# Attention on one core: Q's write issued ahead of the broadcast reads of the inverse sums

**Profile.** One profiled execution on the slowest core, in us unless ns is written; L12 is line 12 of the kernel. 1 busy time (PEld: TensorE's weight loads), 2 busy tenths in 40 slices (PEclk: granted clock), 3 DMA queues, 4 the chain that ended last, 5 costly groups with the idle time before them and its releaser, 6 DMA issues.

```text
span 2224.9 us, 48753 instructions
## 1 busy us (share of the span) xinstructions
PE 1832.0 (82%) x15898; PEld 1347.1 (61%) x15898; DVE 1226.0 (55%) x3686; ACT 909.1 (41%) x1862; POOL 946.0 (43%) x921
## 2 busy tenths in 40 slices
PE   6948888888889854439998295999999899999997
PEld 5945555566656534427776294766666666666665
DVE  4866778788888743325554632445444554544442
ACT  4534555555555532113332112444444444433342
POOL 3841333343433330002222002566666666666655
PEclk9977999999999975559999555999999999999999
DMA  5614445555545521110000003233333333333312
GB/s 162 210 31 94 111 114 126 116 123 118 120 113 125 118 56 34 46 45 22 29 29 30 9 2 132 82 106 87 90 103 89 87 87 99 92 85 88 85 26 28
DMA packets 211857, 186.32 MB, mean 84 GB/s; under 512 B 157136, under 2 KB 192464, under 8 KB 205648
## 3 DMA queue, kind: packets, MB, share of 16 engines
q1 hardware_dynamic: 184912, 141.12, 23.4%
q0 software_dynamic: 26880, 44.36, 9.3%
HBM read 134.51 MB, written 50.44 MB: 83 GB/s over the span
## 4 chain that ended last, share of the span: by engine, by line
issue 32%; SPq 17%; POOL 16%; DMA 15%; PE 10%; DVE 4%; PEld 4%; ACT 1%; POOLq 1%; DVEq 0%; PEldq 0%; ACTq 0%
SPq L416 13%; POOL arena L573 6%; DMA q_halves<-arena 4%; DMA score_table<-arena 4%; DMA out<-hidden,arena 4%; POOL arena L599 4%; PEld psum L1486 4%; PE psum L1522 3%; POOL out L608 3%; SPq L455 3%; PE psum L1539 1%; POOL hidden L508 1%; POOL arena L513 1%; DVE arena L981 1%; PE psum L1396 1%
## 5 line engine op out<-in xcount | busy, mean ns | idle before, releaser
L573 POOL TENSOR_TENSOR arena<-arena 128x376 f16<-128x376 f32 x320 | 350.7, 1186 | 578.0 <-ACT arena L644 561.9
L1522 PE MATMUL psum<-arena,hidden 128*128 128x376 f16 x3072 | 502.7, 323 | 42.5 <-DVE arena L1191 36.4
L1522 PEld LDWEIGHTS psum<-arena,hidden 128*128 128x128 f16 x3072 | 296.4, 98 | 244.7 <-DVE arena L1191 53.2
L644 ACT ACTIVATE arena<-arena 128x376 f16<-128x376 f32 (+5 forms) x610 | 287.5, 474 | 59.5 <-DVE arena L1191 53.6
L981 DVE CUSTOM_DVE_ANT_0 arena<-psum,constants 128x188 f32<-128x188 f32 x768 | 228.7, 347 | 148.5 <-PE psum L1256 147.2
L1191 DVE SCALAR_TENSOR_TENSOR arena<-psum,arena 128x376 f32<-128x376 f32 x256 | 140.2, 548 | 281.8 <-ACT arena L821 186.0
L821 ACT ACTIVATE arena<-psum 128x376 f32<-128x376 f32 x256 | 124.0, 484 | 400.5 <-PE psum L1522 381.5
L644 ACT ACTIVATE arena<-psum 128x188 f32<-128x188 f32 (+8 forms) x467 | 174.1, 400 | 267.9 <-PE psum L1408 46.4
L1539 PE MATMUL psum<-hidden,arena 128*128 128x256 f16 (+1 forms) x2304 | 256.7, 273 | 15.0 <-POOL arena L573 15.0
L1539 PEld LDWEIGHTS psum<-hidden,arena 128*128 128x128 f16 (+1 forms) x2304 | 229.0, 103 | 39.6 <-POOL arena L573 18.1
L693 ACT ACTIVATE arena<-psum 128x564 f32<-128x564 f32 x256 | 164.1, 641 | 134.0 <-PE psum L1270 132.4
(11 more groups left out here) (153 smaller groups left out, 2966.7 us busy)
## 6 DMA issues: line engine op xcount, KB each, us to landing
arena<-q_halves SPq DMA_DIRECT2D x384, 47.0 KB, 2.2
arena<-k_halves SPq DMA_DIRECT2D x384, 47.0 KB, 2.2
arena<-e_g SPq DMA_DIRECT2D x16, 1024.0 KB
arena<-e_u SPq DMA_DIRECT2D x16, 1024.0 KB
arena<-e_d SPq DMA_DIRECT2D x16, 1024.0 KB
arena<-x_t SPq DMA_DIRECT2D x32, 376.0 KB, 3.4
weighed<-arena POOLq DMA_DIRECT2D x32, 376.0 KB, 3.9
token_table<-arena SPq DMA_DIRECT2D x8, 799.0 KB
```

The lines of the kernel that those rows point to most:

```text
L573: nc.gpsimd.tensor_tensor(dst, f, hi, ALU.subtract).then_inc(ready, 1)
L644: return nc.scalar.activation(dst, src, ACT.Copy, scale=scale)
L1522: last = mm(bank[2 * (s % 2) + i][:, 0:CHUNK], w_, a, start=n == 0, stop=n == 5)
```

**Starting point.**

| what | value |
| --- | --- |
| time, median of 3 runs | 2225.61 us (2225.08 to 2228.68) |
| the profiled execution's own time | 2226.74 us |
| its span in the profile | 2224.9 us |
| TensorE, busy in the span | 1832.0 us (82%) |
| VectorE | 1226.0 us (55%) |
| ScalarE | 909.1 us (41%) |
| GpSimd | 946.0 us (43%) |
| TensorE, busy from 490 to 570 us (attention) | 71.21 of 80 us, granted clock 0.98 |
| VectorE, busy from 490 to 570 us | 64.54 of 80 us |
| DMA, share from 490 to 570 us | 0.51 |

**Task.**

```python
def _L0_attn_ref(x, W_q, W_k, W_v, W_o, W_down_kv, W_up_k, W_up_v):   # x = layernorm(h)
    q = x @ W_q
    latent_kv = (x @ W_k + x @ W_v) @ W_down_kv
    k_rec, v_rec = heads(latent_kv @ W_up_k), heads(latent_kv @ W_up_v)   # 16 heads of 16
    scores = einsum('bhqd,bhkd->bhqk', heads(q), k_rec) / sqrt(256) * decay
    attn = softmax(scores, axis=-1)
    return einsum('bhqk,bhkd->bhqd', attn, v_rec).transpose(...) @ W_o
h = h + _L0_attn_ref(_layernorm(h), ...)
```

**Patch.** One line of the sync queue's program moves up: the wait for Q's low half and Q's write now come before the wait for the inverse sums' write and the four broadcast reads. K's write stays at the end of the body.

```diff
@@ -445,6 +445,7 @@
                     sp.dma_start(r_dram[:, :].rearrange("h (q n) -> (h q) n", q=4), RS[0:64, :]).then_inc(rs_out, 16)
                 if valid(b + 1):
                     read(KD, None, k_dram, b + 1, (0, 0, 1), 1 - par, st_in)
+                write(q_dram, b + 3, QS, ql_ready, q_out)
                 if valid(c):
                     sp.wait_ge(rs_out, 16 * c + 16)
                     hold(sp)
@@ -454,7 +455,6 @@
                     for g in range(4):
                         sp.dma_start(RD[64 * (g % 2):64 * (g % 2) + 64, g // 2 * S:(g // 2 + 1) * S],
                                      heads[g].unsqueeze(1).broadcast_to((4, HD, S))).then_inc(rd_in, 16)
-                write(q_dram, b + 3, QS, ql_ready, q_out)
                 write(k_dram, b + 3, KS2, kl_ready, k_out)
             batches(sp, spread_halves)
             meet(sp)
```

**Predicted.** The prediction took the sync queue's loop, waiting for Q's write to land, to bound attention. Ending TensorE's 1.34 us wait in about 27 batches saves 36 us: 2225.6 - 36 = 2189 us, range 2174 to 2208.

**After the run.** Faster: a run takes 1.6% less time than it did.

The kernel after takes 2189.0 us (median of 4 runs, 2188.07 to 2193.2); the ratio to the kernel before is 0.9844, with a 95% interval of 0.9818 to 0.9869, so it is some 1.6% faster.

What follows compares the result with a forecast made beforehand.

Steps and rivals of the forecast that it cites:

- That the queue bounds attention, and TensorE waits for K's read: Attention: the sync queue's loop makes a batch about 19.6 us; TensorE waits for K's read 32.1 us in 24 times.
- That Q's low half is ready two microseconds early: Attention: GpSimd makes Q's low half by 519.27, two microseconds before the queue reaches the broadcast reads at 521.57.
- That the queue's loop alone falls to 17.0 us, but the batch only to 18.3: Attention: issuing Q's write 2.6 us earlier shrinks the queue's loop, but only TensorE's wait of 1.34 us a batch ends.
- The sum of 27 x 1.34 = 36 us: Attention: about 27 batches each lose TensorE's 1.34 us wait for K's read, so 2225.6 - 36 = 2189.
- That the division could take over: Attention: broadcast reads now follow Q's write, so the division and output projection's low half may wait, making the gain smaller.
- the way to slower: Attention: Q's write waits for GpSimd, holding the broadcast reads; late division stalls TensorE 0.5 us more a batch, 2240 us; slower 0.04.
- this ring: Attention, K's write moved too: K's low half, K's write, broadcast reads, division, its product's low half, output projection; expected 2230 to 2265 us.

**Why the prediction was right.**

It gave 2189 us with a range of 2174 to 2208, and the kernel took 2189.0. The mechanism held; that the number is met to the microsecond is partly luck, as the sum below shows.

**The main cause.** Before, the sync queue issued Q's write last but one and then stood still for about 2.4 us a batch until it had landed, and this queue's loop of 19.66 us set the batch: from 250 to 730 us the chain of work ran through its small reads for 49.9%, the flight of Q's write for 19.0% and the broadcast reads for 10.0%. With the write ahead of the four broadcast reads, the 2.2 us of their issue fall into the flight, the queue's wait for it is gone (61.7 us in 26 times before, none after, both from 250 to 750 us), and the batch is 18.41 us. The runs show it from both sides. Two more transfers with 0.94 us of issue, put on the loop of the kernel before, cost 36 us; the same two put into the queue's stand behind K's write cost about 5 us. Half of the move, the write behind the second of the four reads, took 2190.8 us, the whole gain.

**That the queue bounds attention, and TensorE waits for K's read.** Right. TensorE's wait for K's read was 32.4 us in 24 times from 250 to 730 us, and is 0.5 us once with the write ahead. Two more transfers on the queue, with nothing added to TensorE's work, made the batch 1.10 us longer. It was read from who waited last: the shares of busy time (TensorE 82% of the whole span, the queue not in the table at all) would have named TensorE.

**That Q's low half is ready two microseconds early.** Right for the old pace, and nearly used up at the new one: in the batch shown GpSimd ends it at 522.16 us and the write starts at 522.40. In no batch of the loop is the write held up by more than some 0.3 us. The queue's waits for GpSimd's halves, 27.2 us in 34 times, are nearly all for K's low half, whose write starts a median of 1.44 us after the broadcast reads, where 0.19 us is the gap without a wait. The prediction didn't name this wait; it stands in the room that the queue has now.

**That the queue's loop alone falls to 17.0 us, but the batch only to 18.3.** Right. The batch came to 18.41 us, and to 18.28 with half of the move. The queue waits for the compute engines 32.8 us from 250 to 730 us, some 1.3 us a batch, which leaves about 17.1 us of its own; this is an estimate from those waits, not a loop that ran by itself. Taking the saving of the queue, 2.6 us, as the gain would have given 27 x 2.6 = 70 us.

**The sum of 27 x 1.34 = 36 us.** The total was met, its parts only nearly. The batch fell by 1.25 us, 31 us over the 25 periods of the loop. By K's writes, whose place in the body is the same in both kernels, the way from the first of all to the last of all fell from 601.4 to 565.9 us, so by 35.5: 2.0 us ahead of the loop, 30.3 in it and 3.2 behind it. So the term per batch was 0.1 us too large, and the bodies outside the loop gave more than the two batches that the prediction had counted for them; the two misses offset each other. The kernel before itself took 2222.3 us in the median beside the later runs, 3 us less than the 2225.6 that the sum started from, so the gain isn't known to the microsecond either.

**That the division could take over.** It was named as a risk, and it costs little in this kernel: the output projection waited for GpSimd 6.2 us in 12 times before and 7.7 in 8 after, from 250 to 750 us. How near it lies showed when the broadcast reads were pushed later. With a wait for the landing of Q's write put ahead of them the kernel took 2236.3 us, and the output projection waited 38.9 us in 24 times; with K's write ahead of them too it took 2339.6 us. With two more transfers issued ahead of Q's write in the kernel after, the output projection's wait was 16.8 us in 17 times and the batch 0.39 us longer. For the way to slower the prediction gave 2240 us by 0.5 us a batch; its condition, that Q's write itself is held up by GpSimd, came about by 0.3 us at the most.

**What stays open.** The kernel with the wait for the landing lost the overlap and the early division together. Its batch of 19.92 us is issuing and flight in the queue for some 19.6, which speaks for the queue's loop. Its chain of work passed through the flight of Q's write in 20 of 24 batches, but also through the flight of the broadcast reads in 11; no run takes away the overlap alone. Nor does a run change the landing of Q's writes alone. With landings of 2.8 us but without the overlap the gain was gone, so they don't carry it, but with half of the move the batch fell by 1.38 us where the write was issued only some 1.1 us earlier, so they may have helped there. The 5 us of the two transfers behind K's write don't show in attention: in the profiled execution its batch was 19.50 us, below the 19.66 of the kernel before. Where they arise isn't known.

The Trainium skill, page "DMA: Bandwidth & Descriptors", section "Rules for kernel authors", says to issue a DMA early, compute, and wait for its semaphore late, so that its fixed cost overlaps. The trace of the kernel after agrees, with a turn: what overlaps here with the 3.3 us of the write's flight is not computing but the issuing of other transfers.

**What to carry to other kernels.**

A queue that issues many small transfers in one order is an engine like the others: add up its issuing and the waits inside it, and compare that with the batch. Put a write that is read back soon ahead of transfers that nobody needs at once, but only if its data are ready by then, since its wait holds back all that follows; the same step with K's write, whose low half came 4.6 us after Q's, took 150 us more than the kernel after. The gain is what the bounding engine stops waiting, not what the queue saves, so half a move may be worth a whole one.

**What the runs showed of the hardware.**

**The issuing adds up.** A body issues 24 small reads, in groups of six that take 2.7 to 3.0 us each, four broadcast reads in 2.2 us, and three writes of 0.4 to 0.5 us: some 15 us of a batch of 18.4 us. One transfer's issue is still the smaller part: the reads start 0.47 us apart and take a median of 2.3 to 2.5 us from issue to landing. But the flights overlap and the issues don't, so the issues add up. The Trainium skill, page "DMA: Bandwidth & Descriptors", section "Issuing engines are not separate DMA queues", calls the time to initiate a DMA usually small relative to the DMA itself. For one transfer the rows agree, 0.47 us beside 2.5; for the loop it was the sum that counted.

**In a wait of some 3.7 us TensorE's clock halved.** With K's write ahead of the broadcast reads too, TensorE stood still from 520.5 to 524.15 us, waiting for the division. Windows of 2 us; the granted clock is the column behind POOL's busy time:

```profile
518.00:520.00 2.00, 2.00 (x30) 1.25 (x28) 1.57 (x7) 1.07 (x3) 0.00 (x0) 1.00 0.22 65
520.00:522.00 2.00, 0.49 (x7) 0.27 (x4) 1.57 (x7) 1.43 (x4) 0.63 (x1) 1.00 0.50 111
522.00:524.00 2.00, 0.00 (x0) 0.00 (x0) 0.00 (x0) 0.00 (x0) 1.73 (x4) 0.79 0.47 101
524.00:526.00 2.00, 1.85 (x9) 1.80 (x10) 0.00 (x0) 0.00 (x0) 1.98 (x4) 0.50 0.51 111
...
528.00:530.00 2.00, 2.00 (x21) 0.57 (x19) 2.00 (x7) 1.95 (x6) 0.85 (x2) 0.50 0.40 78
530.00:532.00 2.00, 2.00 (x24) 1.78 (x22) 1.59 (x9) 1.20 (x4) 0.37 (x1) 1.00 0.39 102
```

The granted clock fell from 1.0 (2.4 GHz) to 0.5 (1.2 GHz) and stayed there until about 530 us. The twelve matmuls of the output projection took 2.77 us in place of the 1.35 to 1.48 us that the chain shows for them in the kernel after. So a wait in this ring costs twice: from 250 to 730 us the granted clock was 0.86 in that run and 1.00 in the kernel after. This is a part of why that order cost 150 us and not the 40 to 75 us that I had expected. The Trainium skill, page "TensorE: Matmul & The Clock Gate", section "What's actually happening", has the throttled clock as the default and activity as what releases it; these rows agree: the clock rose again only after TensorE had worked at half of it for some 6 us.
